# Overlapping edge ranks with one-hot transposes, linear attention's products with normalisation, and the experts' bias sum with the choice

## The diff under test

Three edits, each in its own stage.

1. Sort: the first two key loads are issued in the counting block. The transposes of the one-hots move into the block of the ranks, in three of its seven banks; VectorE ranks first and multiplies by `is_hi` behind the ranks.
2. Scatter's phase: the order of TensorE's groups. Linear attention's 36 groups come first (0 to T0 = 36), four of them (AHEAD) between the second means and the second variances; the 30 table groups come last. The weights' slots and loads follow that order; VectorE reduces `wh` behind the second centring; ScalarE's copies go around the square roots. `feat` gets a buffer of its own, z's buffer serves as `qt` in the next phase, three buffers of the softmax lie in `feat`, and `rstd` lies in `q_sb`.
3. Experts: one block holds the choice on VectorE, exp on ScalarE, and `b2_rest` on TensorE, with its own bank; the main block begins with the transposes and then the first layer.

```diff
+        keyed = [ctx.enter_context(g.semaphore(f"keyed{i}")) for i in range(2)]
+        chunks = [(a, min(KT, ET - a)) for a in range(0, ET, KT)]
+
+        def load_keys(sp, i):
+            a, n = chunks[i]
+            sp.dma_start(keys[:, i % 2, 0:n * P],
+                         src_by_tile_d[:, a * P:(a + n) * P].partition_broadcast(P)).then_inc(keyed[i % 2], 16)
...
+                load_keys(sp, 0)
+                load_keys(sp, 1)
...
-        transposes(g, "lo_turn", [is_lo[:, t, :] for t in range(ET)],
-                   lambda j, n: is_lo_t[:, j * 8:j * 8 + n, :], BF16, per_bank=8, by="scalar")
...
+            turn_bank = [bank[banks_n - 3 + i][:, :].bitcast(BF16).rearrange("p (a n) -> p a n", n=P) for i in range(3)]
...
+                for j in range(turns_n):
+                    if j >= 3:
+                        pe.wait_ge(lo_copied, j - 2)
+                    for t in range(j * per_turn, min(ET, (j + 1) * per_turn)):
+                        mm = pe.transpose(turn_bank[j % 3][:, t % per_turn, :], is_lo[:, t, :], g.ident_bf[:, :])
+                    mm.then_inc(lo_turned, 1)
+                pe.wait_ge(lo_copied, turns_n)
...
+            @block.scalar
+            def _(act):
+                for j in range(turns_n):
+                    n = min(per_turn, ET - j * per_turn)
+                    act.wait_ge(lo_turned, j + 1)
+                    act.activation(is_lo_t[:, j * per_turn:j * per_turn + n, :], turn_bank[j % 3][:, 0:n, :],
+                                   ACT.Copy).then_inc(lo_copied, 1)
...
-                for b in range(banks_n):
-                    n = min(per_bank, ET - b * per_bank)
-                    ts = slice(b * per_bank, b * per_bank + n)
-                    dve.wait_ge(found, b + 1)
-                    dve.tensor_tensor(picked[:, ts, :, :],
-                                      bank[b][:, 0:n * 2 * RT].rearrange("p (t a h) -> p t a h", a=2, h=RT),
-                                      is_hi[:, ts, :].unsqueeze(2).broadcast_to([P, n, 2, RT]), ALU.mult)
...
+                for b in range(banks_n):
+                    n = min(per_bank, ET - b * per_bank)
+                    ts = slice(b * per_bank, b * per_bank + n)
+                    dve.wait_ge(found, b + 1)
+                    ins = dve.tensor_tensor(picked[:, ts, :, :],
+                                            bank[b][:, 0:n * 2 * RT].rearrange("p (t a h) -> p t a h", a=2, h=RT),
+                                            is_hi[:, ts, :].unsqueeze(2).broadcast_to([P, n, 2, RT]), ALU.mult)
+                g.link(dve, ins)
...
+    K0 = RT
     V0 = K0 + KC * NC
     F0 = V0 + RT
-    GROUPS = F0 + KC
+    T0 = F0 + KC
+    GROUPS = T0 + 3 * RT
+    AHEAD = 4
+    SLOT = (2, 0, 1)
...
+            sp.dma_start(flat(w[0]), d["m_Wq"]).then_inc(reloaded[0], 16)
             sp.dma_start(wh[:, :], d["l_Wh"]).then_inc(wh_in, 16)
+            sp.dma_start(flat(w[1]), d["m_Wk"]).then_inc(reloaded[1], 16)
+            sp.dma_start(flat(w[2]), d["m_Wv"]).then_inc(reloaded[2], 16)
             for dst, src in loads:
                 sp.dma_start(dst, src).then_inc(w_in, 16)
-            for i, n in enumerate("qkv"):
-                sp.wait_ge(summed, (i + 1) * RT)
-                sp.dma_start(flat(w[i]), d[f"m_W{n}"]).then_inc(reloaded[i], 16)
-                if i < 2:
-                    for r in range(RT):
-                        job = i * RT + r
-                        sp.wait_ge(emptied, RT + job + 1)
-                        sp.dma_start(outs[i][r * P:(r + 1) * P, :], row[:, job % R, :]).then_inc(stored[job % R], 16)
-            sp.wait_ge(summed, K0)
-            sp.dma_start(flat(w[0]), d["m_W1"]).then_inc(reloaded[0], 16)
-            sp.wait_ge(summed, V0)
-            sp.dma_start(flat(w[1]), d["m_W2"]).then_inc(reloaded[1], 16)
+            for done, slot, name in ((K0, 0, "m_W1"), (V0, 1, "m_W2"), (F0, 2, "g_Wq"), (T0, 0, "g_Wk"), (T0, 1, "g_Wv")):
+                sp.wait_ge(summed, done)
+                sp.dma_start(flat(w[slot]), d[name]).then_inc(reloaded[slot], 16)
...
+            def group(n):
+                if n == 2:
+                    pe.wait_ge(s_centred, 2 * NC)
+                if n >= 4 and n - 4 < T0:
+                    pe.wait_ge(mix_out, n - 3)
+                elif n >= 4:
...
+                else:
+                    i, r = jobs[n - T0]
+                    pe.wait_ge(reloaded[SLOT[i]], 32 if i == 0 else 48)
+                    terms = [(z[:, k, r * P:(r + 1) * P], w[SLOT[i]][:, k, :]) for k in range(KC)]
...
+            pe.wait_ge(x_in, 16 * KC)
+            means(0, x)
+            variances(0)
+            means(1, xn)
+            for n in range(AHEAD):
+                group(n)
+            variances(1)
+            for n in range(AHEAD, T0):
+                group(n)
+            pe.wait_ge(z_done, KC)
+            pe.wait_ge(w_in, 16 * len(loads))
+            for n in range(T0, GROUPS):
+                group(n)
...
-                if layer == 1:
-                    dve.wait_ge(wh_in, 16)
-                    g.link(dve, dve.tensor_reduce(top[:, 0:1], wh[:, :], AX.X, ALU.max, apply_absolute_value=True))
-                    dve.tensor_scalar(top[:, 0:1], top[:, 0:1], 2.0 ** -20, None, ALU.max).then_inc(topped, 1)
...
+                if layer == 1:
+                    dve.wait_ge(wh_in, 16)
+                    g.link(dve, dve.tensor_reduce(top[:, 0:1], wh[:, :], AX.X, ALU.max, apply_absolute_value=True))
+                    dve.tensor_scalar(top[:, 0:1], top[:, 0:1], 2.0 ** -20, None, ALU.max).then_inc(topped, 1)
...
+            squares(0, xn)
+            roots(0)
+            squares(1, z)
+            act.wait_ge(topped, 1)
+            for n in range(AHEAD):
+                mix(n)
+            roots(1)
+            for n in range(AHEAD, K0):
+                mix(n)
+            act.wait_ge(w_in, 16 * len(loads))
+            act.wait_ge(s_scaled, 2 * NC)
+            for k in range(KC):
+                act.activation(z[:, k, :], z[:, k, :], ACT.Identity, scale=gain[:, k:k + 1],
+                               bias=shift[:, k:k + 1]).then_inc(z_done, 1)
+            for n in range(K0, T0):
+                mix(n)
...
-        on_vector(g, [
-            lambda dve: dve.memset(shares[:, :, :], 0.0),
-            lambda dve: dve.memset(own_b1[:, :, :, :], 0.0)] + [
-            (lambda dve, e=e: dve.tensor_scalar(own_b1[:, e, :, REST + e], b1_of[:, e, :], 0.0, None, ALU.max))
-            for e in range(n_e)] + [
-            lambda dve: dve.tensor_reduce(one[:, :], prob[:, :, :], AX.X, ALU.max),
-            lambda dve: dve.tensor_tensor(prob[:, :, :], prob[:, :, :], wide(one[:, :]), ALU.subtract)])
-        on_scalar(g, f"e{level}_exp", [lambda act: act.activation(prob[:, :, :], prob[:, :, :], ACT.Exp)])
...
+            @choosing.tensor
+            def _(pe):
+                pe.wait_ge(own_sem["own_in"], 1)
+                pe.matmul(b2_bank[0:K, :], g.ident[0:n_e, 0:K], b2[:, :], start=True, stop=False)
+                for e in range(n_e):
+                    for f in range(F):
+                        mm = pe.matmul(b2_bank[0:K, :], own_b1[:, e, f, :], w2[:, e, f, :], start=False,
+                                       stop=(e == n_e - 1 and f == F - 1))
+                mm.then_inc(own_sem["b2_summed"], 1)
+
+            @choosing.scalar
+            def _(act):
+                act.wait_ge(own_sem["shifted"], 1)
+                act.activation(prob[:, :, :], prob[:, :, :], ACT.Exp).then_inc(own_sem["raised"], 1)
+                act.wait_ge(own_sem["b2_summed"], 1)
+                act.activation(b2_rest[:, :], b2_bank[0:K, :], ACT.Copy)
...
+                g.link(dve, dve.tensor_reduce(one[:, :], prob[:, :, :], AX.X, ALU.max))
+                dve.tensor_tensor(prob[:, :, :], prob[:, :, :], wide(one[:, :]),
+                                  ALU.subtract).then_inc(own_sem["shifted"], 1)
+                g.link(dve, dve.memset(own_b1[:, :, :, :], 0.0))
+                for e in range(n_e):
+                    ins = dve.tensor_scalar(own_b1[:, e, :, REST + e], b1_of[:, e, :], 0.0, None, ALU.max)
+                ins.then_inc(own_sem["own_in"], 1)
+                g.link(dve, dve.memset(shares[:, :, :], 0.0))
+                g.link(dve, dve.tensor_scalar(prio[:, :], g.numbers_f[:, 0:n_e], -1.0, float(n_e), ALU.mult, ALU.add))
+                dve.wait_ge(own_sem["raised"], 1)
+                g.link(dve, dve.tensor_reduce(one[:, :], prob[:, :, :], AX.X, ALU.add))
+                g.link(dve, dve.reciprocal(one[:, :], one[:, :]))
+                g.link(dve, dve.tensor_tensor(prob[:, :, :], prob[:, :, :], wide(one[:, :]), ALU.mult))
+                g.link(dve, dve.tensor_copy(left[:, :, :], prob[:, :, :]))
+                greatest(True)
+                greatest(False)
...
-                    pe.wait_ge(sem["b2_in"], 1)
+                    pe.wait_ge(sem["shares_in"], 1)
...
```

(43 more changed lines are left out.)

105 lines of the change are left out of this document (45 added, 60 removed).

## The program it belongs to

```python
xn = layernorm(x)
x = x + L0_gnn(xn, edge_index, edge_attr) + L0_mix(xn)   # edge attention with 8 heads + feed-forward; linear attention
x = x + L0_lstm(layernorm(x))                            # LSTM over the 1250 nodes, 512 units
xn = layernorm(x)
x = x + L1_gnn(xn, edge_index) + L1_mix(xn)              # sum over neighbours; linear attention
x = x + moe(moe(layernorm(x), 4 experts), 8 experts)
```

```python
probs = softmax(x @ Wr); chosen = one_hot(top_2(probs))
h = relu((x * chosen) @ W1[e] + b1[e]); y = h @ W2[e] + b2[e]
return sum over e of y[e] * probs[e]
```

## The kernel as it stood

| | before |
|---|---|
| median of 3 runs | 6638.22 us (6629.69 to 6639.87) |
| profiled execution | 6640.45 us |
| its span | 6638.7 us |
| TensorE busy | 5250.1 us, 79% of the span |
| VectorE busy | 3805.6 us, 57% |
| ScalarE busy | 1884.9 us, 28% |
| GpSimd busy | 676.7 us, 10% |

### Profiler output for the unedited kernel

The page is one execution under the profiler, slowest core; times in us unless marked ns, Lnnn a source line. Parts: engine busy times, 40 slices in busy tenths (PEclk is TensorE's granted clock), DMA queues, the critical chain, the costliest instruction groups (busy, mean ns, idle before and its releaser), DMA issues. The chain is left out here.

```text
span 6638.7 us, 407100 instructions
## 1 busy us (share of the span) xinstructions
PE 5250.1 (79%) x179105; PEld 3613.6 (54%) x179105; DVE 3805.6 (57%) x22336; ACT 1884.9 (28%) x8915; POOL 676.7 (10%) x716
## 2 busy tenths in 40 slices
PE   1697947789877788777887778887777777887999
PEld 1243424567655666555665556665555555554545
DVE  6408757566666666666666666666656666574111
ACT  1112038533333333333333333333333333200000
POOL 0635425100000000000000000000000000251000
PEclk7899979899999999999999999999999999998999
DMA  2216455201000010000000000100000000221110
GB/s 78 86 50 156 121 139 161 95 23 30 8 0 0 9 30 23 0 0 6 27 28 0 0 0 20 30 11 0 0 0 0 0 0 0 80 80 50 67 35 13
DMA packets 172012, 241.51 MB, mean 36 GB/s; under 512 B 90361, under 2 KB 130937, under 8 KB 167826
## 3 DMA queue, kind: packets, MB, share of 16 engines
q0 software_dynamic: 41952, 116.33, 6.4%
q1 hardware_dynamic: 129714, 120.73, 5.9%
HBM read 224.38 MB, written 12.61 MB: 36 GB/s over the span
## 5 line engine op out<-in xcount | busy, mean ns | idle before, releaser
L1607 PE MATMUL l_bank<-l_w,l_hp 128*32 128x128 f16 x160000 | 2486.0, 220 | 829.2 <-DVE l_hp L1895 800.2
L1607 PEld LDWEIGHTS l_bank<-l_w,l_hp 128*32 128x32 f16 x160000 | 2254.8, 97 | 1437.6 <-DVE l_hp L1895 1389.1
L1859 DVE STREAM_TRANSPOSE agg<-l_bank 128x128 f32<-128x128 f32 x2500 | 792.7, 317 | 1182.4 <-PE l_bank L1607 1012.0
L1735 ACT ACTIVATE l_th<-l_z 128x8 f32<-128x8 f32 x2500 | 523.7, 209 | 2159.0 <-DVE l_z L1865 2159.0
L1617 PE MATMUL l_spare<-l_w 128*2 128x512 f16 x12120 | 865.2, 379 | 7.1 <-issue 7.1
L2081 POOL DMA_INDIRECT ga_rows<-r_table,dst_t x176 | 166.8, 948 | 4637.6 <-DMA r_table<-c_r 4512.0
L1740 ACT ACTIVATE l_tc<-l_th 128x2 f32<-128x2 f32 x2500 | 490.4, 196 | 465.5 <-DVE l_th L1882 465.5
L1871 DVE SCALAR_TENSOR_TENSOR l_terms<-l_th 128x4 f32<-128x4 f32 x2500 | 356.7, 143 | 256.9 <-ACT l_th L1735 256.9
L1889 DVE TENSOR_TENSOR l_hp<-l_go,l_tc 128x2 f16<-128x2 f32 x2500 | 421.9, 169 | 132.2 <-ACT l_tc L1740 1.4
L1865 DVE TENSOR_REDUCE l_z<-agg 128x8 f32<-128x24 f32 x2500 | 447.6, 179 | 42.6
L1895 DVE TENSOR_TENSOR l_hp<-l_full,l_hp 128x2 f16<-128x2 f32 x2500 | 422.6, 169 | 44.1 <-DVE l_full L1890 0.6
(11 more groups left out here) (428 smaller groups left out, 4918.0 us busy)
## 6 DMA issues: line engine op xcount, KB each, us to landing
w<-in_g_W SPq DMA_DIRECT2D x128, 128.0 KB, 2.1
w<-in_l_Wx SPq DMA_DIRECT2D x128, 128.0 KB, 2.1
keys<-in_src_by_tile SPq DMA_DIRECT2D x7, 1344.0 KB, 6.7
e_w<-in_e_W SPq DMA_DIRECT2D x2, 4096.0 KB
e_chosen<-chosen SPq DMA_DIRECT2D x24, 256.0 KB, 5.9
wh<-in_l_Wh SPq DMA_DIRECT2D x1, 4096.0 KB, 17.2
late<-in_l_Wh SPq DMA_DIRECT2D x1, 4096.0 KB, 18.4
late<-in_l_Wx SPq DMA_DIRECT2D x1, 4096.0 KB, 12.9
```

Of the source, the lines that this page charges most:

```text
L1607: mm = pe.matmul(banks[par][q][32 * j:32 * j + 32, 0:128], hp[:, par, k, 30 - 30 * v:62 - 30 * v], w16[:, half, k, j, 256 * q + 128 * v:25 ...
L1735: act.activation(th[:, 2 * q:2 * q + 2, 1:], z[:, q, :].rearrange("p (j m) -> p j m", m=GATES), ACT.Tanh, scale=2.0 ** -Z_BITS).then_inc(s ...
L1859: dve.transpose(turn[:, par, q, :, 1:33], banks[par][q][:, 0:128].rearrange("p (m r) -> p m r", r=32)).then_inc(s_turned[q], 1)
```

## On the chip

Run time went down by 1.2%.

| | before | after |
|---|---|---|
| median of 4 runs each, side by side | 6638.36 us (6629.69 to 6639.87) | 6560.22 us (6556.01 to 6562.88) |
| span of the profiled execution | 6638.7 us | 6560.1 us |

The ratio is 0.9881, 95% interval 0.9869 to 0.9894: 78 us less. The forecast was 6565 us.

A forecast was written before the change was run, and what follows sets the result against it. Recurrence matmuls dominate but are untouched; elsewhere gaps bind where engines wait for one another. Gains 24.0 (sort) + 32.1 (scatter's phase) + 8.0 + 8.8 (experts) = 72.9 us, giving 6565 us; range 6555 to 6577, with rivals partly in 6552 to 6586.

The forecast's parts named there:

- the multiplications: Sort: VectorE's seven multiplications of `picked` move behind ranking and cost 4.5 us, against ranking starting 28.5 us earlier.
- The bound for a blank held up: Sort: if both early key loads held up the blank table (some 8 us), 4 us would be lost once.
- Both holes: Scatter's phase, TensorE: gaps of 9.8 us before the second variances and 20.2 us before the first table product vanish.
- The tail: Scatter's phase: VectorE's 13 scale steps behind the last table sum are exposed, 2.4 us; last row's store beside them, 2.1.
- the four groups: Scatter's phase: groups 0 to 3 run on TensorE between second means and variances, 13.7 us, and the variances keep the high clock.
- the centring's wait: Scatter's phase: group 2 waits for the third centring, over at 230.4 as wh's 8.7 us reduction now stands behind it; not late.
- Two asides of the prediction: Scatter's phase: moving table sums later would free the scatter; last table sum about 54 us earlier than the old last product.
- chosen shares: Rival, chance 0.07: experts' chosen shares come late, each us beyond 7.5 is lost; at 16 late both levels give nothing, 6582.
- the table load: Experts, level 0: exp's table load on ScalarE, 1.28 us (2.66 with a drain), is hidden behind the 10.3 us sum.
- scatter: Rival, chance 0.07: GpSimd's scatter sets its phase's end; 12 us lost at 0.3 us more per scatter, all 32 at 0.42.
- keys: Rival, chance 0.04: sort's keys late or ranking slowed beside ScalarE; at 0.14 us more per rank the gain is gone, 6589.
- a longer step of the recurrence: Rival, chance 0.03: recurrence's step lengthens because tiles and code lie elsewhere; 29 ns per step decides, 45 ns gives 6677.

The follow-up runs named there:

- the first run on the tail: Changed kernel with the 13 scale steps ahead of table sum 22: phase 281.5 us, from last sum to next phase 4.24 us.
- the changed kernel's second profile: The changed kernel unchanged, timed again beside the kernel before: median 6552.81 us, ratio 0.9888.
- the parts alone: Kernel before with only the sort's, the scatter phase's or the experts' edit: ratios 0.9961, 0.9943, 0.9972.
- keys late and the hole: Changed kernel with key loads back in the ranks block (sort's end 161.7 us); with AHEAD = 0, wh reduction first, or both (phase 281.8, 286.3, 294.3).
- tail, columns early and all: Changed kernel with scale steps early (phase 281.5 us), q last too (279.1), own_b1 filled in router's block (choices 13.7, 19.7), all together (median 6562.29).

## Afterwards

### Why the prediction was right

**The sort** (24.0, measured 24.3). The first rank was put near 79 (79.33), the multiplications at 4.5 us (4.02): the ranks began 28.3 us earlier and the multiplications behind them cost 4.0, which is the gain. The bound for a blank held up was not needed.

**The scatter's phase** (32.1, measured 32.7). Both holes went, 30.0 us, the low clock in the variances 2.4 (11.13 to 8.76) and at the first table products 2.1 (9.10 to 7.03). The tail cost 2.6: from the end of the last sum to the next phase 3.8 us, where before it was 1.2 from the end of ScalarE's last copy. These add to 31.9; the 0.8 left over is the size of the phase's own spread. The prediction named VectorE's 13 steps for the tail and the store beside them; the first run on the tail shows that the store would have cost the same alone. The forecast took the four groups for what fills the hole; the runs say that the moved reduction does more by itself (12.5 us against 8.0). The sum was the same, since the centring's wait (230.4 on the old axis) had been worked out with it; the reason given was only half of it, and that the number came out right with it is partly luck. A reader who had carried over "put groups ahead of the variances" alone would have got 5.8 us less. The copies put between the two rounds of square roots brought no table load, as forecast: the phase has one, at 180.47, and the roots of 221.07 follow the copies of 214.46 to 217.52 without another. Two asides of the prediction don't follow from its own terms. Sums that did not hold the scatter up where they stood can't free it by coming later, and the scatter's maximum stands where it stood (240.3 us behind the sort's end, 239.1 before). And the last table sum, put "about 54 us" earlier than the old last product, is 58 earlier by the prediction's own sum (491.1 against 457.1 − 24.0); it ended at 432.2, 58.9 earlier.

**The experts** (16.8; measured 19.9 over the two choices). Sum at level 1, 17.2 predicted, 17.3 measured (6250.77 to 6268.03); at level 0, 10.3 and 10.6. So close a match is luck: in the changed kernel's second profile the same sums took 18.4 and 11.8 us, within the bounds. Mis-sized were smaller terms: the columns of `own_b1`, priced at 1.59 from a row in which each instruction waited for the one before it, took 0.66; ScalarE's copy and the block change, priced at 1.3, took 0.97; the transposes, priced at 1.8, took 1.25, at the high clock. But 17.8 is the better number for the gain: the stretches around the choices move with the clock, so I take from the level-0 router's last copy to the end, 512.0 us as a mean over the three profiles without this edit, 494.2 over the nine with it and with its experts' code unchanged. The chosen shares were not late: the two that the first product needs were issued at 6272.94 and 6273.31 and landed 3.1 and 3.6 us later, by 6276.9, and VectorE waited for ScalarE's relu, until 6278.53. That is 1.5 us of slack before VectorE, but TensorE's second layer, which takes the product, starts only at 6287.55.

At level 0 the table load is in its place beside the sum (ScalarE's timeline):

```profile
6068.26 1.28 ACT L2379 ACT_TABLE_LOAD   x1 [32.44 <-PEq L77]
6069.55 0.24 ACT L2379 ACTIVATE e_prob<-e_prob 128x40 f32<-128x40 f32 x1
```

The exp begins 0.01 us behind the load. The Trainium skill (ScalarE: Activation LUTs, What ACT_TABLE_LOAD costs) counts a drain of about the load's own length with each switch; this trace shows none at this place, where ScalarE had been idle for 32.44 us. Either way it is hidden.

**The total.** 72.9 predicted, 76.9 in the four stretches (24.3 + 32.7 + 10.1 + 9.8), and 1.7 more from the others. The rivals that would have taken it back (scatter, chosen shares, keys) are refuted by the rows above. The last, a longer step of the recurrence, did not come either: it was 6.6 us shorter, 2.6 ns a step. Three runs that spread 10 us were my ground against it; over all experiments the kernel before spreads 23 us (6625.88 to 6648.61). The recurrence is also two thirds of the time (4332 of 6639 us), not the "5 in 6" that the prediction says.

### What to carry to other kernels

Where TensorE waits in a hole, look first at what the engine it waits for was doing just before: here one 8.7 us reduction ahead of the centring made most of the hole, and work put into the hole alone moved what was left of it (4.4 us of 9.8) to the next wait. When an engine that sheltered others' small work is no longer late, list everything that ends at the barrier with it (here the scale steps and one store), since only removing all of it brings anything. Sum a gain over stretches cut at the same instructions, and give a number that is smaller than the spread of the stretches the change doesn't touch only from its own stretch.

### What the hardware did that I had not expected

**The recurrence has another length from one measurement to the next.** Its matmuls in the page of the changed kernel's first profile:

```profile
L1654 PE MATMUL l_bank<-l_w,l_hp 128*32 128x128 f16 x160000 | 2486.7, 220 | 823.4 <-DVE l_hp L1942 801.0
```

In the page of its second, measured later:

```profile
L1654 PE MATMUL l_bank<-l_w,l_hp 128*32 128x128 f16 x160000 | 2484.3, 220 | 816.3 <-DVE l_hp L1942 799.7
```

The stretch took 4325.6 and 4314.0 us in one and the same kernel. By the groups of kernels that were timed side by side it was 4325.6 and 4332.2 (first table), 4314.0 to 4318.5 (the parts alone), 4316.7 to 4318.9 (keys late and the hole) and 4327.5 to 4332.7 (tail, columns early and all), and the kernel before beside them took 6638.36, 6628.98, 6629.99 (a single run) and 6642.25: the length goes with the group more than with the kernel, up to 18.7 us. The last three groups ran on three different chips, so chip and time of measuring can't be told apart.

The traces do show where the difference lies. Cut the 2500 steps into tenths of 250. The second, fourth, sixth and eighth tenths took 426.4 to 426.7 us each, 1705.6 to 1706.5 together, in all fourteen profiles. In the first, third, fifth and seventh SP also loads weights (70 to 72 loads each, none in the others) and TensorE puts other products between the steps; these four and the ninth, which has no such load, took 2184.3 to 2202.5 together. Nearly all of the spread is there (18.2 us), so the step by itself is the same everywhere, 1.71 us, and the matmul stays at 220 ns. Which of the added work varies was not tried and is open. It is why only kernels timed side by side are compared here, and why 6560 and 6553 for the same kernel don't contradict each other.

**One program, two courses of the clock at the experts.** The level-1 router took 16.91 us in one profile of the changed kernel (above) and 14.20 in the other:

```profile
6222.91 14.20 PE L91 MATMUL e_router_bank<-e_wr,xn 128*128 128x8 f32 x80 [1.85 <-PEq L2347]
```

Windows over the router's start in both (from:to length, busy us (count) of TensorE, its weight loads, VectorE, ScalarE and GpSimd, granted clock, DMA share, GB/s), 16.91 us first:

```profile
6231.00:6233.00 2.00, 1.59 (x9) 1.62 (x10) 0.02 (x2) 0.00 (x0) 0.00 (x0) 0.68 0.00 0
6233.00:6235.00 2.00, 2.00 (x11) 2.00 (x11) 0.33 (x2) 0.00 (x0) 0.00 (x0) 0.50 0.03 8
```

14.20 us:

```profile
6223.00:6225.00 2.00, 2.00 (x19) 2.00 (x20) 0.29 (x2) 0.00 (x0) 0.00 (x0) 1.00 0.00 0
6225.00:6227.00 2.00, 2.00 (x17) 2.00 (x16) 0.30 (x3) 0.00 (x0) 0.00 (x0) 0.81 0.03 8
6227.00:6229.00 2.00, 2.00 (x11) 2.00 (x10) 0.24 (x2) 0.00 (x0) 0.00 (x0) 0.50 0.00 0
```

Before the router TensorE had stood still for 1.85 us in both. The clock falls to its low level of 1.2 GHz (0.50) in the one at once, in the other some 3 us later, and there the rows show TensorE busy for 2.00 of 2.00 us, with matmuls of 8 columns, while it falls. Nine profiles have this same code of the experts: three have choices of 14.3 and 21.7 us and 492.3 us from the level-0 router's last copy to the end, five have 15.5 to 15.6, 22.8 to 22.9 and 495.3 to 495.4, and the one with the experts' edit alone has 14.1, 23.4 and 494.2. The first two courses part before this router, in the sum of level 0 (8.72 against 9.97 us) and the second layer behind it (7.13 against 8.83); from the level-1 router's start to the end both take 328.7 to 328.8 us, since the shorter router is followed by a longer choice. What decides between them was not tried. A gain of 3 us in the experts is therefore no gain until it shows in both.
